# Both halves of D11 ahead of P6 in the iterations of a two-layer expert kernel

**Profiler page.** The page is one execution under the profiler, slowest core; times in us unless marked ns, Lnnn a source line. Parts: engine busy times, 40 slices in busy tenths (PEclk is TensorE's granted clock), DMA queues, the critical chain, the costliest instruction groups (busy, mean ns, idle before and its releaser), DMA issues.

```text
span 505.4 us, 6930 instructions
## 1 busy us (share of the span) xinstructions
PE 500.5 (99%) x2257; PEld 415.6 (82%) x2257; DVE 344.1 (68%) x540; ACT 258.6 (51%) x443; POOL 213.0 (42%) x238
## 2 busy tenths in 40 slices
PE   9999999999999999999999999999999999999997
PEld 8788888888888888888888888888888888888886
DVE  3988675666566666675566556767767567897884
ACT  5655434532444555443443244465555469886642
POOL 2987034530014445544552001574677663575000
PEclk9999999999999999999999999999999999999999
DMA  7857201232322443333211013316442331000057
GB/s 209 167 158 219 84 21 43 87 79 64 74 95 76 108 128 77 107 86 89 62 45 59 0 42 126 122 67 204 131 131 78 101 127 64 0 2 0 1 85 166
DMA packets 77416, 45.31 MB, mean 90 GB/s; under 512 B 50500, under 2 KB 68932, under 8 KB 77380
## 3 DMA queue, kind: packets, MB, share of 16 engines
q1 hardware_dynamic: 74852, 44.21, 30.8%
q10 hardware_dynamic: 2528, 0.66, 0.6%
HBM read 31.47 MB, written 13.37 MB: 89 GB/s over the span
## 4 chain that ended last, share of the span: by engine, by line
PE 98%; ACT 0%; POOL 0%; issue 0%; DVE 0%; DVEq 0%; ACTq 0%; POOLq 0%
PE out_ps L712 17%; PE out_ps L714 17%; PE out_ps L713 17%; PE up_ps L712 15%; PE up_ps L713 15%; PE up_ps L714 15%; PE up_ps L903 1%; PE out_ps L805 1%; PE out_ps L804 1%; PE out_ps L802 1%; PE out_ps L726 0%; PE up_ps L742 0%; POOL wd_lo L604 0%; PE up_ps L747 0%; PE aux_ps L888 0%
## 5 line engine op out<-in xcount | busy, mean ns | idle before, releaser
L983 ACT ACTIVATE hid_hi<-up_ps 128x512 fp32r<-128x512 f32 x159 | 95.4, 600 | 126.0 <-DVE up_ps L1259 93.2
L598 POOL TENSOR_TENSOR wu_lo<-stage_up,wu_hi 128x896 fp32r<-128x896 f32 x32 | 68.1, 2128 | 196.1 <-ACT wu_hi L993 196.1
L712 PE MATMUL out_ps<-hid_hi,wd_hi 128*128 128x512 f32 x368 | 143.7, 390 | 0.1
L713 PE MATMUL out_ps<-hid_lo,wd_hi 128*128 128x512 f32 x368 | 143.2, 389 | 0.0
L714 PE MATMUL out_ps<-hid_hi,wd_lo 128*128 128x512 f32 x368 | 143.2, 389 | 0.0
L1259 DVE TENSOR_TENSOR up_ps<-up_ps,u 128x512 f32<-128x512 f32 x141 | 98.5, 699 | 55.9 <-PE up_ps L714 51.9
L712 PE MATMUL up_ps<-x_hi,wu_hi 128*128 128x512 f32 x329 | 128.3, 390 | 0.1
L713 PE MATMUL up_ps<-x_lo,wu_hi 128*128 128x512 f32 x329 | 128.1, 389 | 0.0
L714 PE MATMUL up_ps<-x_hi,wu_lo 128*128 128x512 f32 x329 | 128.0, 389 | 0.0
L1267 DVE SCALAR_TENSOR_TENSOR hid_lo<-up_ps,hid_hi 128x512 fp32r<-128x512 f32 x159 | 108.5, 683 | 23.2 <-ACT hid_hi L983 23.2
L712 PEld LDWEIGHTS out_ps<-hid_hi,wd_hi 128*128 128x128 f32 x368 | 69.1, 188 | 14.8 <-POOL wd_lo L604 0.5
(11 more groups left out here) (142 smaller groups left out, 381.1 us busy)
## 6 DMA issues: line engine op xcount, KB each, us to landing
held_share<-spill SPq DMA_DIRECT2D x12, 512.0 KB, 2.8
stage_up<-in_L_cond_expert_wi_dram SPq DMA_DIRECT2D x32, 128.0 KB, 2.9
stage_dn<-in_L_cond_expert_wo_dram SPq DMA_DIRECT2D x16, 256.0 KB, 3.2
stage_dn<-in_L_cond_share_wo_dram SPq DMA_DIRECT2D x12, 256.0 KB, 4.4
back<-held_share SPq DMA_DIRECT2D x12, 256.0 KB, 3.7
stage_up<-in_L_cond_share_wi_dram SPq DMA_DIRECT2D x22, 128.0 KB, 3.5
spill<-held_share SPq DMA_DIRECT2D x6, 256.0 KB, 3.5
mix<-in_x_dram SPq DMA_DIRECT2D x4, 256.0 KB, 3.1
```

The lines of the kernel that those rows point to most:

```text
L598: pool.tensor_tensor(wu_lo[:, j, :, :], stage_up[:, j, 1:8, :], wu_hi[:, j, :, :].bitcast(f32), ALU.subtract).then_inc(wu_ready, 1)
L712: pe.matmul(ps, hi_w, hi_m, start=start, stop=False, skip_group_check=True)
L713: pe.matmul(ps, hi_w, lo_m, start=False, stop=False, skip_group_check=True)
L983: act.activation(dst, src, ACT.Relu).then_inc(hi_done, 1)
```

**Old kernel.**

| | before |
|---|---|
| time, median of 3 | 507.11 us (506.95 to 507.26) |
| the profiled execution: its time | 507.2 us |
| its span | 505.4 us |
| TensorE (PE) busy | 500.5 us, 99% |
| VectorE (DVE) busy | 344.1 us, 68% |
| ScalarE (ACT) busy | 258.6 us, 51% |
| GpSimd (POOL) busy | 213.0 us, 42% |
| granted clock | 1.0 of full speed |

**Computes.**

```python
def _dense(x, wi, wo):
    return jax.nn.relu(x @ wi) @ wo
s0, s1, s2 = (_dense(hidden_states, share_wi[i], share_wo[i]) for i in range(3))
expert_out = out_a * wa + out_b * wb          # two _dense with selected weights
g = softmax(relu(concat([expert_out[:, 0], s0[:, 0], s1[:, 0], s2[:, 0]]) @ gate_w1) @ gate_w2)
x = x + expert_out * g[:, 0] + s0 * g[:, 1] + s1 * g[:, 2] + s2 * g[:, 3]
h = gelu(x @ fc1_w.T + fc1_b)
x = x + concat([h @ fc2_w.T + fc2_b, h @ experts_w[idx].T + experts_b[idx]])
```

**Patch.** In the iterations with the common order, the second half of D11 now comes directly ahead of P6. Iteration 44 had that order already.

```diff
-        LATE_21 = [44]
...
-                if it in LATE_21:
-                    down(it, "11", 1)
-                    up(it + 1, "P6")
-                else:
-                    up(it + 1, "P6")
-                    down(it, "11", 1)
+                down(it, "11", 1)
+                up(it + 1, "P6")
                 up(it + 1, "P2")
                 down(it, "21", 0)
                 up(it + 1, "P7")
```

**Predicted.** The prediction took TensorE to bound the kernel where the change acts, full in the steady iterations, so nothing could be gained. It summed 507.1 + 0.1 (iteration 40) = 507.2 us, range 506.7 to 508.0.

**After the run.** Change in run time: +0.13%.

The kernel after takes 507.78 us (median of 21 runs, 507.45 to 509.61), the kernel before 507.11 us in the same series (21 runs, 506.92 to 507.49). The ratio is 1.0013, with a 95% interval of 1.0007 to 1.0019: slower by 0.67 us, a small loss (0.13%) that is clear of the noise.

What follows compares the result with a forecast made beforehand.

Steps and rivals of the forecast that it cites:

- "no change": Whole kernel: time within 0.2% of the kernel before, chance 0.89; faster had 0.04, slower 0.07.
- TensorE is full in the steady iterations: Steady iteration: 15 products take 10.20 us, TensorE busy throughout; reordering can only open a gap or leave none.
- U2 would end early enough for P7: Steady iterations: U2 ends at 160.47, P7's load could go at 160.52, 0.14 us ahead of its time: no wait.
- The strongest way to a slower result: Rival: 0.14 us of room used up, each of 44 P7s waits some 0.1 us: 511.5 us; slower overall had 0.07.
- D11's second half needs only what the first half had waited for: The 44 swapped iterations: moving D11's second half ahead of P6 brings it no new wait; no size given.
- iteration 40 hands the delay on: Iteration 40: U3 ends at 430.49, near P4's due load; 0.05 to 0.1 us may be lost, about as much at P3.
- The step that failed: VectorE, U2 to U3: delay passed on only where it has no idle time; iteration 40 named, 0.1 us in the sum.

**Why the prediction was right.**

The forecast was 507.2 us, "no change", with a range of 506.7 to 508.0 us; the measured 507.78 us lies in the range and within 0.2%. The reasons that it gave for "no change" hold in the steady iterations, but the main cause of the measured 0.67 us was one that it did not name: 0.1 us was forecast. That the range held it is in part luck, since the term that it left out was worked out nowhere and happened to be small.

The main cause, shown: in iteration 28 the gate's first product, which stands directly behind P7 on TensorE, waited for the gate's partial sums on VectorE. They stand behind U2 in VectorE's order, and U2 comes 0.68 us later since P6 does. The weight load sat idle for 0.73 us, and by the starts in the traces of both kernels TensorE's products were 0.57 us later behind it. With the new order in that iteration alone the kernel took 507.63 us; with the new order everywhere but there, 507.10 us; with the new order everywhere and the gate product one product later, 507.00 us; the kernel before took 507.12 us beside them.

That TensorE is full in the steady iterations and nothing can be gained there: right. With the new order everywhere and the gate product one place later the ratio is 0.9994, and its interval (0.9986 to 1.0003) includes 1.

That U2 would end early enough for P7, with 0.14 us to spare: right. In the kernel after the timeline of the steady iteration, whose rows answer to the ones that this was worked out from, reads:

```profile
start us, us, engine line op out<-in xcount [idle before <-releaser]
...
159.04 0.39 PE L712 MATMUL up_ps<-x_hi,wu_lo 128*128 128x512 f32 x1
...
159.52 0.69 DVE L1253 TENSOR_TENSOR u<-up_ps,p_copy 128x512 f32<-128x512 f32 x1 [1.64 <-issue]
...
160.40 0.19 PEld L710 LDWEIGHTS up_ps<-x_hi,wu_hi 128*128 128x128 f32 x1
```

U2 ends at 159.52 + 0.69 = 160.21; a load follows such an end by 0.05 us, so it could have gone at 160.26, and it went at 160.40, its regular time: 0.14 us to spare, as forecast. The strongest way to a slower result, a small wait of P7 in each of 44 iterations with 511.5 us, did not come.

That D11's second half needs only what the first half had waited for: not so in one iteration. In iteration 46 the kernel has it wait for one more result of VectorE; the list of waits shows no idle time for it.

That iteration 40 hands the delay on, with 0.05 to 0.1 us at P4's load and about as much at P3's: right. P4's load came 0.05 us late and P3's 0.10 us, the first just 0.05 us after U3's end (430.79 to 430.84); by the products' starts TensorE lost 0.07 us. There VectorE has no gap above 0.04 us between U2 and U3, in the kernel after as before:

```profile
427.19 0.69 DVE L1253 TENSOR_TENSOR u<-up_ps,p_copy 128x512 f32<-128x512 f32 x1 [1.87 <-PE up_ps L712]
...
430.11 0.68 DVE L1253 TENSOR_TENSOR u<-up_ps,u 128x512 f32<-128x512 f32 x1
...
430.84 0.19 PEld L710 LDWEIGHTS up_ps<-x_hi,wu_hi 128*128 128x128 f32 x1
```

The step that failed is the one that counts where the delay is passed on: only where VectorE has no idle time from U2 to U3, and then to U3 and P4, with iteration 40 as the one place. Iteration 28 meets the same condition (VectorE goes from U2 to U3 with no gap above 0.04 us, before as after). There P4 has room: in the kernel after it starts 2.16 us after U3 does, against 0.91 us in iteration 40. The one that waits reads another result that VectorE makes between U2 and U3, the gate's partial sums, which TensorE read 0.05 us after their end already in the kernel before. The term left out is 0.57 us; with it the sum would have been 507.1 + 0.1 + 0.57 = 507.8 us, and 507.78 was measured.

The Trainium skill says in "PSUM — Partial Sum Buffer", section "Engine vs sequencer instructions", that the queues of ScalarE, VectorE and GpSimd are strict FIFO. The traces agree: in the kernel after VectorE sat idle for 2.85 us before U2 in iteration 28, until 302.32, and the gate's sums, whose input from ScalarE was there at 295.86, stand behind U2 and started only at 303.52. The sums take 1.00 us and would fit into that idle time; a kernel with the sums ahead of U2 was not tried.

The Trainium skill says in "Trainium Kernel Development and Optimization", section "Performance Expectations", that matmul busy time is a bad measure of how near a kernel is to its roofline, since matmuls are pipelined, and that the share of peak FLOPs reached (MFU) and the busy share of weight loads are the good ones. This trace agrees on the first point: the wait shows as only 0.31 us of idle time on the matmuls, and what it cost was 0.57 us. The busy time of the weight loads in that stretch fell by 0.55 us (8.53 to 7.98), close to the cost. But their share is 83% (8.45 of 10.20 us) in the steady stretch, where TensorE has no gap, so 100% is not what a full TensorE shows here.

**What to carry to other kernels.**

When an instruction is moved, list all that stands behind its consumer on the other engine's queue up to that engine's next idle time, not the next result of the same chain only, and for each the place where it is read. The reader that appears in one iteration only (here the gate product) is the one that is overlooked when one steady iteration is taken for all: the list of waits for weight loads, beside the timeline of each special iteration, shows it. A result that is read 0.05 us after its end, as the gate's sums were here, has no room at all for a move of one product (0.68 us). Putting its reader one product later, too, cost nothing here, since TensorE had another product to do.

**What the runs showed of the hardware that was not expected.**

One gap stayed the same wherever it was looked up: a weight load starts 0.05 us after the end of the VectorE instruction that it waits for (304.52 to 304.57, and 304.76 to 304.81 with iteration 28 alone in the new order). A weight-load wait of 0.73 us cost TensorE 0.57 us. Of the difference, 0.06 us stood ahead of that load in the kernel before too. Most of the rest came back at once: the next product's first load started 0.45 us after the gate's loads began (304.57 to 305.02), and 0.54 us after before (304.16 to 304.70). Why it came sooner was not tried.
